# Four engines' orders set anew in a fused graph network, with the scores' row sums moved and a normalization taken over by ScalarE

**Profile.** One profiled execution on the slowest core, in us unless ns is written; L12 is line 12 of the kernel. 1 busy time (PEld: TensorE's weight loads), 2 busy tenths in 40 slices (PEclk: granted clock), 3 DMA queues, 4 the chain that ended last, 5 costly groups with the idle time before them and its releaser, 6 DMA issues.

```text
span 1445.0 us, 45699 instructions
## 1 busy us (share of the span) xinstructions
PE 1385.2 (96%) x14092; PEld 1300.0 (90%) x14092; DVE 1368.0 (95%) x6094; ACT 1233.1 (85%) x3911; POOL 1014.0 (70%) x1684
## 2 busy tenths in 40 slices
PE   4999999999999999999999999999999999999986
PEld 4888999999999999999999999999999999999975
DVE  3899999999999999999999999999999999999986
ACT  5889988988988888889888889889888889889854
POOL 5577767777777777777777777777777777777663
PEclk9999999999999999999999999999999999999999
DMA  3000100101100101100001000000001001001001
GB/s 113 17 17 17 31 17 31 31 17 31 31 17 31 31 17 31 31 17 31 30 18 31 26 22 31 26 22 31 24 24 31 22 25 31 21 27 31 13 20 37
DMA packets 38112, 39.76 MB, mean 28 GB/s; under 512 B 2416, under 2 KB 37488, under 8 KB 37872
## 3 DMA queue, kind: packets, MB, share of 16 engines
q1 hardware_dynamic: 37872, 36.84, 8.1%
HBM read 20.05 MB, written 16.78 MB: 25 GB/s over the span
## 4 chain that ended last, share of the span: by engine, by line
DVE 47%; PE 32%; issue 16%; POOL 2%; ACT 1%; DMA 0%; DVEq 0%; POOLq 0%; SPq 0%; ACTq 0%
PE bank L330 12%; DVE stats L749 9%; DVE s_prod L802 8%; PE mid L330 7%; PE mid L374 4%; PE bank L386 4%; DVE x L881 4%; DVE masked L759 3%; DVE x_exp L871 3%; DVE x L897 3%; DVE o L900 3%; DVE m_t_lo L817 2%; PE bank L540 2%; DVE o_gam L793 2%; DVE mean_var L753 2%
## 5 line engine op out<-in xcount | busy, mean ns | idle before, releaser
L583 ACT ACTIVATE probs<-masked,neg_max 128x128 f32<-128x128 f32 x1024 | 397.7, 395 | 30.0 <-DVE neg_max L759 30.0
L759 DVE CUSTOM_DVE_ANT_0 masked<-mid,mask 128x128 f32<-128x128 f32 x1024 | 226.9, 287 | 11.4 <-issue 11.4
L802 DVE CUSTOM_DVE_ANT_0 s_prod<-h,wa_rows 128x256 f32<-128x256 f32 x256 | 198.2, 826 | 2.9 <-issue 2.9
L583 ACT ACTIVATION_READ_ACCUMULATOR probs<-masked,neg_max 128x1 f32 x1024 | 198.2, 194 | 0.0
L749 DVE BATCH_NORM_STATS2 stats<-x 128x6 f32<-128x256 f32 x384 | 143.1, 413 | 0.2
L365 PE MATMUL bank<-ident,probs 128*128 128x128 f32 x1024 | 139.7, 274 | 2.5 <-POOL probs L984 1.2
L975 POOL TENSOR_TENSOR xb<-x,b_proj_beta 128x512 f32<-128x512 f32 x64 | 82.5, 1290 | 81.4 <-DVE o_res L875 81.4
L955 POOL TENSOR_TENSOR var_eps<-mean_var,eps 128x2 f32<-128x2 f32 x192 | 43.0, 224 | 137.0 <-DVE mean_var L753 137.0
L958 POOL TENSOR_TENSOR rstd<-var_eps,minus_half 128x2 f32<-128x2 f32 x192 | 133.3, 694 | 0.0
L365 PEld LDWEIGHTS bank<-ident,probs 128*128 128x128 f32 x1024 | 114.2, 140 | 10.9 <-POOL probs L984 1.6
L970 POOL TENSOR_TENSOR h_t_lo<-h_t_full,h_t_hi 128x512 fp32r<-128x512 f32 x64 | 81.8, 1278 | 45.1 <-ACT h_t_hi L645 45.1
(11 more groups left out here) (157 smaller groups left out, 5983.6 us busy)
## 6 DMA issues: line engine op xcount, KB each, us to landing
x<-in_x SPq DMA_DIRECT2D x64, 256.0 KB, 2.8
out_x<-x SPq DMA_DIRECT2D x64, 256.0 KB, 2.2
w_qkv_sb<-in_w_qkv SPq DMA_DIRECT2D x1, 768.0 KB, 5.2
w_v_sb<-in_w_v_t SPq DMA_DIRECT2D x1, 256.0 KB, 5.4
w_proj_sb<-in_w_proj SPq DMA_DIRECT2D x1, 256.0 KB, 5.8
w_q_sb<-in_w_q SPq DMA_DIRECT2D x1, 256.0 KB, 6.4
w_k_sb<-in_w_k SPq DMA_DIRECT2D x1, 256.0 KB, 7.0
w_gat_x<-in_w_gat SPq DMA_DIRECT2D x1, 256.0 KB, 5.8
```

Of the source, the lines that this page charges most:

```text
L583: last = act.activation(probs[:, r, s], masked[:, r, s], ACT.Exp, scale=-1.0, bias=neg_max[:, r, s:s + 1], accum_out=sums[:, r, s:s + 1])
L759: last = dve.tensor_tensor_reduce(out=masked[:, r, s], in0=mid[:, r, s * N:(s + 1) * N], in1=mask[:], scale=1.0, scalar=LARGE, op0=ALU.add ...
L802: last = dve.tensor_tensor_reduce(out=s12_prod[:, b, j], in0=h2[:, i5, b], in1=wa_rows[:, j], scale=1.0, scalar=0.0, op0=ALU.mult, op1=ALU ...
```

**Timings so far.**

| what | value |
|---|---|
| median of three runs | 1447.32 us (1446.82 to 1449.07) |
| time of the profiled execution | 1446.77 us |
| its span in the trace | 1445.0 us |
| PE busy, share of the span | 1385.2 us, 96% |
| DVE busy | 1368.0 us, 95% |
| ACT busy | 1233.1 us, 85% |
| POOL busy | 1014.0 us, 70% |
| granted TensorE clock over the span | 0.999 |
| chain of work that ended last | DVE 47%, PE 32%, issue 16% |

**Computes.**

```python
h = relu(layernorm(x));  x = x + L0(h)   # masked softmax attention, 8 heads, then projection, o + LN(o)
h = relu(layernorm(x));  x = x + L1(h)   # rel = adj.T * (q k^T), divided by its row norm, times v
h = relu(layernorm(x));  x = x + L2(h)   # graph attention:
    # h' = h @ W;  s1 = h' . a1;  s2 = h' . a2        (row sums of the node scores)
    # e = leaky_relu(s1[:, None] + s2[None, :]) * adj; att = softmax(e)
    # elu(att @ h' + beta * h')
h = relu(layernorm(x));  x = x + L3(h)   # adj @ h @ weight + bias
```

**Modification.**

`STREAMS` becomes 10, and every operation of a step gets a function of its own (`s12_of`, `z1_of`, ...). Each engine's step is a new order of these functions with new distances between the pairs. The four row sums (`s12_of`) stand elsewhere in VectorE's order, and GpSimd's products elsewhere in its own. The second layer's `z` is no longer a `tensor_scalar` on VectorE (`normalize(1, ...)`) but two activations on ScalarE (`z1_of`), for which GpSimd makes a shift too (`rs1_of` calls `inverse_root_and_shift` where `inverse_root` was called). The PSUM banks are dealt out anew. The steps 11 to 58 use the common order; those before and after are written out one operation at a time in `first_steps` and `last_steps`. No product, copy or sum is added or dropped otherwise.

```diff
-    STREAMS = 9
+    STREAMS = 10
...
-        z0_bank = bank4[:]
-        q_bank = mid[:, 0]
-        k_bank = bank4[:]
-        v_bank = mid[:, 0]
-        p0_bank = bank6[:]
-        p1_bank = bank5[:]
-        p2_bank = bank4[:]
-        p3_bank = bank5[:]
+        z0_bank = mid[:, 2]
+        q_bank = bank7[:]
+        k_bank = mid[:, 2]
+        v_bank = bank5[:]
+        p0_bank = mid[:, 0]
+        p1_bank = mid[:, 3]
+        p2_bank = bank5[:]
+        p3_bank = bank4[:]
         heads_bank = bank4[:]
-        o_bank = bank6[:]
+        o_bank = bank4[:]
         z1_bank = mid[:, 1]
-        g_bank = bank7[:]
-        v1_bank = mid[:, 2]
-        rel_bank = bank7[:]
-        rel_v_bank = bank7[:]
-        m_bank = mid[:, 3]
+        g_bank = mid[:, 1]
+        v1_bank = mid[:, 3]
+        rel_bank = bank6[:]
+        rel_v_bank = mid[:, 0]
+        m_bank = bank6[:]
         s2_bank = mid[:, 1]
-        att_bank = mid[:, 1]
-        u_bank = bank5[:]
-        y_t_bank = bank6[:]
-        y_bank = mid[:, 3]
-        fold_bank = mid[:, 1]
-        wa_bank = mid[:, 2]
+        att_bank = bank6[:]
+        u_bank = mid[:, 0]
+        y_t_bank = bank7[:]
+        y_bank = bank4[:]
+        fold_bank = bank6[:]
+        wa_bank = mid[:, 1]
...
@@ @block.tensor @@
+            def step(t):
+
+                v1_of(t - 5)
+                y_of(t - 9)
+                q_of(t - 1)
+                pT0_of(t - 2)
+                ssq_of(t - 5)
+                k_of(t - 1)
+                z1T_of(t - 4)
+                relv_of(t - 5)
+                pT1_of(t - 2)
+                pT3_of(t - 2)
+                attT_of(t - 6)
+                yT_of(t - 8)
+                pT2_of(t - 2)
+                mT_of(t - 6)
+                S_of(t - 1)
+                AV_of(t - 2)
+                v_of(t - 1)
+                g_of(t - 4)
+                proj_of(t - 2)
+                z0T_of(t)
+                u_of(t - 6)
+                rel_of(t - 4)
+                s2T_of(t - 5)
+            def first_steps():
+
+                z0T_of(0); first_weights(); value_weights(); q_of(0); k_of(0); S_of(0); v_of(0); z0T_of(1)
+                fold(); q_of(1); pT0_of(0); next_weights(); k_of(1); pT1_of(0); pT3_of(0); pT2_of(0); S_of(1)
...
+            first_steps()
+            for t in range(11, PAIRS - 5):
+                step(t)
+            last_steps()
...
@@ @block.scalar @@
+            def z1_of(p):
+                i = p % 2
+                act.wait_ge(shift_ready[1], done(p))
+                wait_before(act, h_t_psum[1], p)
+                for b in range(2):
+                    last = act.activation(z[1][:, b], x1[:, i, b], ACT.Identity, bias=shift[1][:, b:b + 1],
+                                          scale=rstd[:, 1, b:b + 1])
+                last.then_inc(z_ready[1], 1)
...
+            def step(t):
+
+                pc3_of(t - 2)
+                pc2_of(t - 2)
+                mc_of(t - 6)
+                z0_of(t)
+                ytc_of(t - 8)
+                ohi_of(t - 2)
+                ex0_of(t - 1)
+                h2_of(t - 5)
+                ex1_of(t - 1)
+                gc_of(t - 4)
+                h0_of(t)
+                ex3_of(t - 1)
+                uexp_of(t - 6)
+                e_of(t - 5)
+                ex2_of(t - 1)
+                z1_of(t - 3)
+                v1c_of(t - 4)
+                pc0_of(t - 1)
+                atte_of(t - 5)
+                h3_of(t - 7)
+                qc_of(t)
+                vc_of(t - 1)
+                h1_of(t - 3)
+                h1f_of(t - 3)
+                attc_of(t - 5)
+                kc_of(t)
+                pc1_of(t - 1)
+            def first_steps():
+
+                first_weights(); z0_of(0); h0_of(0); qc_of(0); kc_of(0); z0_of(1); ex0_of(0); ex1_of(0)
+                h0_of(1); ex3_of(0); ex2_of(0); pc0_of(0); vc_of(0); qc_of(1); kc_of(1); pc1_of(0); pc3_of(0)
...
...
@@ @block.vector @@
-            moments_read = [shift_ready[0], ln_rstd[1], shift_ready[2], shift3_ready, ln_rstd[4]]
+            moments_read = [shift_ready[0], shift_ready[1], shift_ready[2], shift3_ready, ln_rstd[4]]
...
-                if on[3]:
-                    normalize(1, p3, x1[:, i3])
...
+            def x1_of(p):
+                i = p % 2
+                dve.wait_ge(o_gam_ready, done(p))
+                dve.wait_ge(o_res_ready, done(p))
+                dve.wait_ge(ln_rstd[LN_O], done(p))
+                if p > 1:
+                    dve.wait_ge(x2_ready, done(p - 2, 2))
+                for b in range(2):
+                    dve.scalar_tensor_tensor(x1[:, i, b], o_gam[:, b], rstd[:, LN_O, b:b + 1], o_res[:, b],
+                                             ALU.mult, ALU.add).then_inc(x1_ready, 1)
...
+            def s12_of(p):
+                i = p % 2
+                dve.wait_ge(h2_ready, done(p))
+                wait_before(dve, e_leaky_ready, p, 2)
+                dve.memset(s12_turn[:], 0.0)
+                for b in range(2):
+                    for j in range(2):
+                        last = dve.tensor_tensor_reduce(out=s12_prod[:, b, j], in0=h2[:, i, b], in1=wa_rows[:, j], scale=1.0, scalar=0.0,
+                                                        op0=ALU.mult, op1=ALU.add, accum_out=s12[:, b, j:j + 1])
+                last.then_inc(s12_ready, 1)
...
+            def x3_of(p):
+                i = p % 2
+                dve.wait_ge(x2_exp_ready, done(p))
+                wait_two_before(dve, x3b_ready, p)
+                wait_two_before(dve, h3_ready, p)
+                dve.scalar_tensor_tensor(x3_up[:, i], pair_rows(u_bank), 0.0, x2_exp[:], ALU.max, ALU.add)\
+                   .then_inc(x3_ready, 1)
...
+            def step(t):
+
+                ssqc_of(t - 5)
+                x4_of(t - 9)
+                attn_of(t - 6)
+                st0_of(t)
+                x2_of(t - 5)
+                x1_of(t - 3)
+                st2_of(t - 5)
+                st1_of(t - 3)
+                mt0_of(t - 1)
+                mt1_of(t - 1)
+                mlo_of(t - 6)
+                olo_of(t - 2)
+                mt2_of(t - 1)
+                mt3_of(t - 1)
+                s12_of(t - 5)
+                ores_of(t - 2)
+                o_of(t - 2)
+                h0lo_of(t)
+                ylo_of(t - 8)
+                ei0_of(t - 1)
+                stO_of(t - 2)
+                x2e_of(t - 6)
+                relm_of(t - 4)
+                x3_of(t - 6)
+                emax_of(t - 5)
+                st3_of(t - 6)
+                ei1_of(t - 1)
+                ogam_of(t - 2)
+            def first_steps():
+
+                st0_of(0); first_constants(); h0lo_of(0); st0_of(1); mt0_of(0); mt1_of(0); mt2_of(0)
+                mt3_of(0); ei0_of(0); h0lo_of(1); ei1_of(0); st0_of(2); next_constants(); last_constants()
...
...
@@ @block.gpsimd @@
+            def rs1_of(p):
+                wait_before(pool, z_ready[1], p)
+                inverse_root_and_shift(1, p, shift[1]).then_inc(shift_ready[1], 1)
...
+            def step(t):
+
+                h1lo_of(t - 5)
+                rs2_of(t - 6)
+                x3b_of(t - 9)
+                rs1_of(t - 4)
+                xb_of(t - 2)
+                pn0_of(t - 2)
+                emask_of(t - 6)
+                rsq_of(t - 5)
+                pn1_of(t - 2)
+                rsO_of(t - 3)
+                pn3_of(t - 2)
+                nrm_of(t - 5)
+                pn2_of(t - 2)
+                rs0_of(t)
+                rs3_of(t - 7)
+            def first_steps():
+
+                rs0_of(0); rs0_of(1); next_constants(); xb_of(0); pn0_of(0); pn1_of(0); pn3_of(0); pn2_of(0)
+                rs0_of(2); last_constants(); xb_of(1); pn0_of(1); pn1_of(1); rsO_of(0); pn3_of(1); pn2_of(1)
...
```

More of the change, by code:

```diff
@@ L314, in step @@
                 if store:
-                    i = (par + 8) % 2
+                    i = (par + 9) % 2
                     sp.wait_ge(x4_ready, done(p_out))
                     sp.dma_start(out_pairs[p_out], x4[:, i]).then_inc(x_out[i], 16)
-            for t in range(PAIRS + 8):
-                step(t, t % 2, 2 <= t < PAIRS + 2 - 2, t >= 8)
+            for t in range(PAIRS + 9):
+                step(t, t % 2, 2 <= t < PAIRS + 2 - 2, t >= 9)
             for i in range(2):
@@ L558, in _, with v1_of, y_of @@
-            run(pe, step, [(0, first_weights), (0, value_weights), (1, fold), (3, folded_weights),
-                          (1, next_weights), (5, last_weights), (2, wa_rows_made)])
+            def v1_of(p):
+                pe.wait_ge(h_lo_ready[1], done(p))
+                bank_free(pe, (max_ready[3], p + 3, 1), (probs_t_ready[1], p + 2, 1), (v1_ready, p - 1, 1))
+                rows(halves(v1_bank), h_t[1], w_v_p, 0, D).then_inc(v1_psum, 1)
+            def y_of(p):
+                pe.wait_ge(y_lo_ready, done(p))
+                bank_free(pe, (o_ready, p + 6, 1), (o_lo_ready, p + 6, 1), (probs_t_ready[3], p + 6, 1),
```

(228 more changed lines are left out.)

821 lines of the change are left out of this document (388 added, 433 removed).

**Outcome.** Change in run time: -4.5%.

The changed kernel takes 1381.16 us (median of four runs, 1380.8 to 1383.43) against 1447.36 us before: a ratio of 0.9546, with a 95% interval of 0.9535 to 0.9557, or 66 us less. A ratio and its interval use only those executions of a kernel that lie within 1.5% of its fastest, which leaves some out in one experiment alone. The span of the profiled execution went from 1445.0 to 1379.0 us.

The account below looks back on a forecast made before the run. VectorE and TensorE were taken to bound the kernel together. Relieving VectorE was to cut the step from 21.71 to 21.1 us, 39 us over 64 steps, plus 5 us off filling and draining: 1403 us, between 1385 and 1430 us.

Parts of the forecast that it names:

- Row sums: On VectorE, two of four take about 1.25 us beside GpSimd products, the others 0.41; kept apart, they save 1.7 us a step.
- The bound after the change: TensorE, its work unchanged, comes next: floor estimated at 20.9 us from the spacing of its products, new step 21.1 us.
- ScalarE at 20.3 us: ScalarE's work a step after the change: 19.2 us before, plus two activations of together 1.09 us, leaving little slack.
- Moving z: The second layer's normalization leaves VectorE for ScalarE, saving VectorE 0.7 us more a step.
- Fill and drain: Time outside the 64 steps, 56 us: gains a step in depth but loses waits by its own orders; 5 us less.
- The other side: ScalarE holds up copies out of PSUM banks, TensorE waits: step 21.9 us, 1465 us in all; slower given chance 0.11.

**Why the prediction was right in direction and wrong in size.**

The prediction was 1403 us, in a range of 1385 to 1430 us; 1381.16 us lies below it.

- **Row sums (right).** Two of four row sums on VectorE stood beside GpSimd products and took 1.25 us instead of 0.42 us; kept apart, they were to save 1.7 us of VectorE's time a step. All 256 went from 198.2 to 94.4 us busy, 1.6 us a step. This is the main cause of the gain: moved alone in the kernel before, they took it from 1447.02 to 1401.76 us and the step from 21.72 to 20.86 us; two spare GpSimd products laid on them in the changed kernel took it from 1381.16 to 1415.45 us. The Trainium skill, on its page "SBUF — State Buffer", section "SBUF: two separate sides", states that of a VectorE instruction with two SBUF inputs and a GpSimd instruction that reads SBUF, the one that starts first has the port pair they share for its whole length, and the other fully blocks. This trace agrees: in the kernel before, a GpSimd product ran from 700.88 to 702.14 us and a row sum from 701.16 to 702.42 us, and again from 702.10 to 703.32 and from 702.35 to 703.60 us; both row sums took 1.25 us and ended 0.3 us after the product.
- **The bound after the change (right engine, wrong size; the step that failed).** TensorE was said to come next, with a floor of 20.9 us and a step of 21.1 us, as ScalarE would leave little slack. TensorE runs without a gap at 20.71 us. So the floor was put 0.2 us too high, and the 0.2 us put on top for ScalarE did not come at all. The error of 0.4 us, 64 times, is 25 us; less the 3 us by which filling and draining took longer than forecast, that is the whole miss of 22 us. The floor had been taken from the spacing of products. The trace of the kernel before held a better number: TensorE's weight load waits 29.5 us in 28 steps, 1.05 us a step, and 21.72 - 1.05 = 20.67 us. That this comes within 0.04 us is in part luck. A wait of 0.2 us a step is still there in the changed kernel, and without the four waits that went, the kernel before gives 21.72 - 0.85 = 20.87 us. The busy shares of the weight load, 930.45 and 971.62 us of 1000, give the full count: it was idle for 1.51 us a step and now for 0.59, which is 0.92 of the 1.02 us saved.
- **ScalarE at 20.3 us (wrong).** It was reckoned as 19.2 us of busy time plus 1.09 us for the two activations of z. Measured: 951 of 1000 us, 19.7 us a step. The 1.09 us were right: in the changed kernel with z put back on VectorE, ScalarE is busy for 899 of 1000 us, 18.6 us a step. The base was wrong, since the same work as before takes 18.6 us in the new order and took 19.2 in the old. Its copies show as 0.6 us long but start 0.48 us apart where they stand back to back, so busy time counts tails, and fewer of them show when an order is packed more tightly.
- **Moving z (wrong as a source of the gain).** It was to take 0.7 us off VectorE and so to help. VectorE did lose 46.9 us of such work, and in the changed kernel it needs 19.3 us a step (931 of 1000 us), where 18.9 us were forecast. But z moved alone in the kernel before left it at a median of 1443.97 us: in its one profiled execution steps fell to 21.0 us, but in 37 of 64 pairs another operation of VectorE, `x_exp`, then started just behind a GpSimd product and took 1.8 us instead of 0.7. Beside the moved row sums, in the old order, the move cost 26 us (1428.13 against 1401.76 us), in a chain of waits in which ScalarE had the largest part and the load of the next `x` another 11%. And in the new order the steady step is 20.71 us with z on either engine. With VectorE below TensorE, its slack buys nothing there.
- **New orders (underrated).** They bring what the row sums leave, 1401.76 - 1381.16 = 21 us. The two profiled executions differ by 24 us: 1.7 us up to the 11th pair, 5.9 us in the 40 steady steps up to the 51st (20.86 to 20.71 us a step), and 16.6 us from there to the end, where TensorE's weight load waited 9.8 us for the row sums' result with the row sums moved alone, and 1.3 us in the changed kernel. Which of the order, the banks and z on ScalarE shortens the last part was not separated; it is not the written-out last steps, since with the common order to the end the time was 1380.24 us.
- **Fill and drain (nearly right).** 56 us outside of 64 steady steps was to become 51; it became 1379.0 - 64 x 20.71 = 54 us.
- **The other side.** ScalarE holding up the rest was named as the way to a slower kernel. Something near it was seen in the old order (21.18 us a step instead of 20.86, with z on ScalarE beside the moved row sums), though TensorE waited there for the row sums' result and not for ScalarE's copies; the new order avoids it.

**What to carry to other kernels.**

When two engines are over 95% busy, look for operations of the same shape with two durations, and at what GpSimd does beside the long ones: here a reorder of four operations on one engine gave two thirds of the gain of a rewritten schedule. To size what is left once the first bound is gone, subtract from the step the next engine's own waits, the weight load's included, that the change will take away; here that gave 20.87 us with the waits that went and 20.67 us with all of them, for a measured 20.71. Before work is moved to an engine with "12% free", follow what its order and the operations behind it wait for, and look again for collisions: two operations that start within 0.02 us of each other can go either way from step to step, and here that was worth 1.1 us each time.

**What the runs showed of the hardware.**

A collision is not bound to the row sums. Moving them alone, in the kernel before, put a GpSimd product over `x1`, two `scalar_tensor_tensor` with both tensors in SBUF, and they went from 0.85 to 1.37 us. It also goes the other way when VectorE is first. In the changed kernel, the timeline of VectorE and GpSimd has:

```profile
704.38 0.85 DVE L1134 SCALAR_TENSOR_TENSOR x_exp<-u_exp,x 128x512 f32<-128x512 f32 x1
704.64 1.19 POOL L1361 TENSOR_TENSOR e_mask<-e_leaky,adj_sb 128x256 f32<-128x256 f32 x1
```

The same `e_mask` took 0.74 us in the kernel before, where it stood apart from `x_exp`: it is 0.45 us longer here, roughly the time that `x_exp` still had to run. With z alone moved to ScalarE in the kernel before, both cases alternated for one pair of operations, `x_exp` (128x512) and GpSimd's `h_t_lo` (128x512): with GpSimd ahead by 0.01 to 0.03 us they took 1.80 and 1.27 us, with VectorE ahead, or the two within 0.01 us, 0.69 and 1.6 to 1.8 us.

An operation with only one tensor in SBUF can be held too. With z back on VectorE in the changed kernel, its two `tensor_scalar` (128x256, the other operands one value a partition) took 0.45 and 0.82 us in the steady steps beside GpSimd products, against a mean of 0.41 us in the kernel before. The maskings, which read PSUM and one tensor in SBUF (`masked<-mid,mask`), kept their length: in the kernel before, 228 of the 1024 had a 128x512 product of GpSimd running throughout and took 288 ns in the mean, the others 286 ns.
